# Two adjacency layers woven together: each late sum directly behind its product, the first groups' partial sums returned through TensorE, a fourth pair of buffers, and a finer passage between the layers

## The edit

- The 32 ticks of the passage are laid out anew: the squares and the norms become steps of their own, behind the normalisation, and each later step comes two ticks later than before (turning the tangent three); units of a new panel start two pairs later. Two more units are therefore late ones.
- In the late stage VectorE adds the key of unit n directly behind the product of unit n, and not behind the product of unit n + 1. The third PSUM slot opens four units later.
- The sum of a first panel's last group is no longer added by VectorE. TensorE first multiplies the stored partial sum by the identity into PSUM, the units add to it there, and ScalarE copies it out once.
- Of the four 1 MB ring entries that the late stage takes over from the input features, one becomes a fourth buffer for `chi` and a fourth for `keys`, from unit `LATE0 + 30` on.
- The constants are awaited by TensorE before the second panel only, and by VectorE at pair 2. Evacuations of `acc` in the woven stage come one pair later, ahead of that pair's row sum.

```diff
@@ -32,7 +32,7 @@
 PAIRS = NPAN * PPP
 EARLY = 3
 RING = 7
-EXTRA = 4
+EXTRA = 3
 CB = 3
 KB = 3
 SB = 3
@@ -41,11 +41,12 @@
 
 
 
-(T_EVAC, T_FOLD, T_DEG, T_INV, T_LIN, T_RES, T_STATS, T_STD, T_RSTD, T_X1, T_LOGA, T_LN, T_FAC, T_XT, T_TURN, T_XTT,
- T_PRP, T_PRCR, T_ROWS, T_COPY, T_LOADL) = (0, 0, 1, 2, 3, 4, 5, 6, 7, 8, 9, 10, 11, 12, 13, 14, 15, 16, 16, 17, 19)
-T_LOADX, T_SCALEX = 5, 9
-T_UNITS = 18
-T_OWN = 21
+(T_EVAC, T_FOLD, T_DEG, T_INV, T_LIN, T_RES, T_STATS, T_STD, T_RSTD, T_X1, T_SQ, T_NRM, T_LOGA, T_LN, T_FAC, T_XT,
+ T_TURN, T_XTT, T_PRP, T_PRCR, T_ROWS, T_COPY, T_LOADL) = (0, 0, 1, 2, 3, 4, 5, 6, 7, 8, 9, 10, 11, 12, 13, 14,
+                                                           16, 16, 17, 18, 18, 19, 21)
+T_LOADX, T_SCALEX = 6, 10
+T_UNITS = 20
+T_OWN = 23
 
 
 def early_groups():
@@ -128,7 +129,7 @@
 
 
 
-SLOT_TWO, SLOT_THREE = LATE0, LATE0 + 44
+SLOT_TWO, SLOT_THREE = LATE0, LATE0 + 48
 
 
 def slot_plan():
@@ -171,7 +172,7 @@
     entries, held, count, out = list(range(RING)), {}, {}, []
     for i, (kind, j) in enumerate(kinds):
         if i == late + RING - 1:
-            entries = [RING, RING + 1, RING + 2] + entries + [RING + 3]
+            entries = list(range(RING, RING + EXTRA)) + entries
         e = entries.pop(0)
         entries.append(e)
         count[e] = count.get(e, 0) + 1
@@ -215,16 +216,16 @@
 
     pair_of = {n: g for g, n in UNIT_AT.items()}
     at_pair, at_unit = {}, {}
-    for k, (p, _, _) in enumerate(GROUPS):
-        if p >= EARLY:
+    for k, (p, _, a) in enumerate(GROUPS):
+        if a == NPAN - 1:
             continue
         e = ENDS[k]
-        if e in pair_of and pair_of[e] + 2 < PAIRS:
-            at_pair[pair_of[e] + 2] = k
+        if e in pair_of and pair_of[e] + 3 < PAIRS:
+            at_pair[pair_of[e] + 3] = k
         elif e < N_EARLY:
             at_unit[N_EARLY + 1] = k
         else:
-            at_unit[e + 3] = k
+            at_unit[e + 1] = k
     return at_pair, at_unit
 
 
@@ -236,6 +237,21 @@
     if _a == NPAN - 1:
         ROW_LOAD_AT.setdefault(ROWS_OF[_k][2] + 2, []).append(_k)
 
+
+
+MORE = LATE0 + 30
+
+
+def buffer_of(n, few):
+
+    if n < MORE:
+        return n % few, n - few if n >= few else None
+    k = (n - MORE) % (few + 1)
+    return (few, n - few - 1 if n > MORE else None) if k == 0 else ((MORE + k - 1) % few, n - few - 1)
+
+
+
+LAST_OF_EARLY = {ENDS[k]: k for k, (p, _, a) in enumerate(GROUPS) if p < EARLY and a == NPAN - 1}
 GROUP_OF_FINAL = [max(k for k, (q, _, _) in enumerate(GROUPS) if q == p) for p, _ in FINALS]
 
 
...
@@ -290,6 +306,15 @@
         def entry(e):
 
             return ring[:, e * CH:(e + 1) * CH] if e < RING else xA[:, (e - RING) * CH:(e - RING + 1) * CH]
+
+        def chi(n):
+
+            b, _ = buffer_of(n, CB)
+            return chi_few[:, b, :] if b < CB else xA[:, EXTRA * CH:EXTRA * CH + BP]
+
+        def keys(n):
+            b, _ = buffer_of(n, KB)
+            return keys_few[:, b, :] if b < KB else xA[:, EXTRA * CH + BP:EXTRA * CH + 2 * BP]
 
         def loaded(kind, j):
 
...
@@ -511,11 +534,15 @@
                 act.wait_ge(x1_ready, r + 1)
                 act.dma_start(x1_d[r], res[:, :]).then_inc(x1_out, 16)
 
+            def squares(r):
+
                 act.wait_ge(rows_out, 16 * r)
                 for k in range(TPP):
                     ins = act.activation(xTt[:, k * D:(k + 1) * D], res[:, k * D:(k + 1) * D], ACT.Square,
                                          accum_out=ss[:, k:k + 1])
                 ins.then_inc(ss_ready, 1)
+
+            def norms(r):
                 act.wait_ge(ss_ready, r + 1)
                 act.activation(nrm, ss, ACT.Sqrt).then_inc(nrm_ready, 1)
 
@@ -556,6 +583,10 @@
                     deviation(r)
                 if tick == T_X1:
                     normalise(r)
+                if tick == T_SQ:
+                    squares(r)
+                if tick == T_NRM:
+                    norms(r)
                 if tick == T_LN:
                     logarithm(r)
                 if tick == T_XT:
@@ -570,12 +601,16 @@
 
             def sigmoids(n):
                 k, p, jt = UNIT[n]
-                b, c, _ = rows_of(n)
-                act.wait_ge(l_in[b], 32 * c)
+                row, c, _ = rows_of(n)
+                act.wait_ge(l_in[row], 32 * c)
                 act.wait_ge(prcr_ready, jt // TPP + 1)
-                if n >= CB:
-                    act.wait_ge(k_ready, n - CB + 1)
-                act.activation(chi[:, n % CB, :], scores[:, b, 1, :], ACT.Sigmoid,
+                b, before = buffer_of(n, CB)
+                if before is not None:
+                    act.wait_ge(k_ready, before + 1)
+                elif b == CB:
+                    act.wait_ge(l0_used, PAIRS)
+                    act.wait_ge(res_ready, NPAN)
+                act.activation(chi(n), scores[:, row, 1, :], ACT.Sigmoid,
                                bias=prcr[:, 2 * jt + 1:2 * jt + 2]).then_inc(c_ready, 1)
                 s, before = SLOT_OF_UNIT[n]
                 if before is not None:
...
@@ -605,6 +640,11 @@
                 act.wait_ge(uT_ready, k)
                 act.wait_ge(sq_ready, k)
                 act.activation(uT, outp, ACT.Copy).then_inc(out_evac, 1)
+
+            def evacuate_early_panel(k):
+                p, _, _ = GROUPS[k]
+                act.wait_ge(kt_used, ENDS[k] + 1)
+                act.activation(acc[:, p * BP:(p + 1) * BP], outp, ACT.Copy).then_inc(out_evac, 1)
 
             def copy_turned(k):
                 act.wait_ge(uT_ready, k + 1)
@@ -694,6 +734,8 @@
                         final(k, n - b)
                 for k in ROW_LOAD_AT.get(n, ()):
                     next_rows(k)
+                if n - F_EVAC - 1 in LAST_OF_EARLY:
+                    evacuate_early_panel(LAST_OF_EARLY[n - F_EVAC - 1])
                 sigmoids(n)
             k = NPAN - 1
             evacuate(k)
@@ -828,9 +870,13 @@
             def key(n):
                 dve.wait_ge(m1_ready, n + 1)
                 dve.wait_ge(m2_ready, n + 1)
-                if n >= KB:
-                    dve.wait_ge(kt_used, n - KB + 1)
-                dve.tensor_tensor(out=keys[:, n % KB, :], in0=slots[SLOT_OF_UNIT[n][0]], in1=chi[:, n % CB, :],
+                b, before = buffer_of(n, KB)
+                if before is not None:
+                    dve.wait_ge(kt_used, before + 1)
+                elif b == KB:
+                    dve.wait_ge(l0_used, PAIRS)
+                    dve.wait_ge(res_ready, NPAN)
+                dve.tensor_tensor(out=keys(n), in0=slots[SLOT_OF_UNIT[n][0]], in1=chi(n),
                                   op=ALU.add).then_inc(k_ready, 1)
 
             def evacuate(k):
@@ -917,25 +963,29 @@
                     if i == L_RSTD + 1:
                         final_shift(k)
 
-            dve.wait_ge(const_in, 16 * N_CONST)
-            dve.tensor_scalar(oma[:, :], alph[:, :], -1.0, 1.0, ALU.mult, ALU.add).then_inc(oma_ready, 1)
-            dve.wait_ge(oma_ready, 1)
-            for k in range(TPP):
-                dve.tensor_copy(bpc2[:, 2 * k:2 * k + 2], bpc[:, :]).then_inc(bpc2_ready, 1)
-            dve.wait_ge(bpc2_ready, TPP)
+            def constants():
+                dve.wait_ge(const_in, 16 * N_CONST)
+                dve.tensor_scalar(oma[:, :], alph[:, :], -1.0, 1.0, ALU.mult, ALU.add).then_inc(oma_ready, 1)
+                dve.wait_ge(oma_ready, 1)
+                for k in range(TPP):
+                    dve.tensor_copy(bpc2[:, 2 * k:2 * k + 2], bpc[:, :]).then_inc(bpc2_ready, 1)
+                dve.wait_ge(bpc2_ready, TPP)
+
             for g in range(PAIRS):
                 r, q = divmod(g, PPP)
                 if r > 0 and q == T_EVAC:
                     evacuate_y(r - 1)
                 if g - 1 in UNIT_AT:
                     key(UNIT_AT[g - 1])
+                if g in EVAC_AT_PAIR:
+                    evacuate(EVAC_AT_PAIR[g])
+                if g == 2:
+                    constants()
                 degree_sums(g)
                 if r > 0:
                     passage(r - 1, q)
                 if g in UNIT_AT:
                     first_product(UNIT_AT[g])
-                if g in EVAC_AT_PAIR:
-                    evacuate(EVAC_AT_PAIR[g])
             evacuate_y(NPAN - 1)
             for n in range(N_EARLY, UNITS):
                 if (n - LATE0) % 2 == 0:
@@ -945,11 +995,9 @@
                 if n == N_EARLY and PAIRS - 1 in UNIT_AT:
                     key(n - 1)
                 first_product(n)
-                if n > N_EARLY:
-                    key(n - 1)
+                key(n)
                 if n in EVAC_AT_UNIT:
                     evacuate(EVAC_AT_UNIT[n])
-            key(UNITS - 1)
             k = NPAN - 1
             for i in range(F_STEPS):
                 factor_step(k, i)
@@ -1028,13 +1076,21 @@
 
             def products(n):
                 k, p, jt = UNIT[n]
-                if is_first(n):
+                begins = is_first(n)
```

(27 more changed lines are left out.)

## The computation

```python
# layer 0
A_prime = alpha * adj + (1 - alpha) * I
inv_deg = where(A_prime.sum(axis=1) == 0, 0, 1 / A_prime.sum(axis=1))
x = layernorm(x + relu((inv_deg[:, None] * A_prime @ x) @ W.T + b))        # x is (8192, 128)

# layer 1
xt = logmap0(x)
def dense_att(a, w, b):
    return a * sigmoid((xt @ w[:d])[:, None] + (xt @ w[d:])[None, :] + b)
s = dense_att(adj.T, w_chi, b_chi) @ xt + dense_att(adj, w_par, b_par) @ xt
out = layernorm(x + proj(expmap0(s)))
```

## The kernel as it stood

| what | value |
|---|---|
| median of three executions | 2388.63 us (2384.08 to 2388.79) |
| the profiled execution's own time | 2391.1 us |
| its span in the trace | 2389.3 us |
| TensorE busy | 1979.4 us (83%) |
| VectorE busy | 2002.5 us (84%) |
| ScalarE busy | 1337.8 us (56%) |
| GpSimd busy | 1288.7 us (54%) |
| DMA, mean over the span | 351 GB/s, 839.16 MB |

### Profiler output for the unedited kernel

The page is one execution under the profiler, slowest core; times in us unless marked ns, Lnnn a source line. Parts: engine busy times, 40 slices in busy tenths (PEclk is TensorE's granted clock), DMA queues, the critical chain, the costliest instruction groups (busy, mean ns, idle before and its releaser), DMA issues.

```text
span 2389.3 us, 17481 instructions
## 1 busy us (share of the span) xinstructions
PE 1979.4 (83%) x4640; PEld 837.9 (35%) x4640; DVE 2002.5 (84%) x1902; ACT 1337.8 (56%) x1619; POOL 1288.7 (54%) x544
## 2 busy tenths in 40 slices
PE   7999999999889979989989746777777777767675
PEld 3444444444334434434434312222222222222221
DVE  5667789888788888888879865899999998999995
ACT  0022134433543453344344576898888888888886
POOL 0002125234345344315315546898898988889895
PEclk9999999999999989999999889999999999999998
DMA  9988899899899889879879977999999999999993
GB/s 350 340 295 335 318 334 393 341 341 377 310 349 395 312 309 395 343 282 378 342 290 382 409 275 262 353 409 409 409 371 409 395 385 392 379 409 367 399 382 121
DMA packets 227569, 839.16 MB, mean 351 GB/s; under 512 B 14465, under 2 KB 22913, under 8 KB 227473
## 3 DMA queue, kind: packets, MB, share of 16 engines
q1 hardware_dynamic: 220672, 817.94, 88.9%
q10 hardware_dynamic: 6800, 20.13, 2.3%
HBM read 829.56 MB, written 8.45 MB: 351 GB/s over the span
## 4 chain that ended last, share of the span: by engine, by line
PE 35%; DVE 26%; issue 20%; ACT 11%; POOL 7%; DMA 0%; ACTq 0%; DVEq 0%; POOLq 0%
PE ps L976 25%; DVE keys L833 10%; PE ps L1036 7%; POOL chi L454 6%; DVE ps L826 6%; DVE dsum L735 5%; ACT ps L592 4%; ACT chi L578 3%; ACT L578 1%; ACT res L508 1%; PE ps L992 1%; PE ps L1012 1%; POOL dsum L462 1%; ACT xTt L516 1%; PE ps L985 1%
## 5 line engine op out<-in xcount | busy, mean ns | idle before, releaser
L454 POOL TENSOR_TENSOR chi<-chi,ring 128x1024 f32<-128x1024 f32 x384 | 937.1, 2452 | 865.6 <-ACT chi L578 748.6
L1036 PE MATMUL ps<-keys,xtA 128*128 128x512 f32 x2048 | 1026.5, 629 | 336.2 <-DVE keys L833 300.0
L976 PE MATMUL ps<-ring,xA 128*128 128x512 f32 x2048 | 921.8, 599 | 23.8 <-DMA wr<-in_w_chi 17.0
L592 ACT ACTIVATE ps<-scores,prcr 128x1024 f32<-128x1024 f32 x512 | 566.4, 1106 | 541.7 <-DVE keys L833 539.4
L1036 PEld LDWEIGHTS ps<-keys,xtA 128*128 128x128 f32 x2048 | 377.7, 197 | 949.8 <-issue 904.3
L833 DVE TENSOR_TENSOR keys<-ps,chi 128x1024 f32<-128x1024 f32 x512 | 622.7, 1216 | 35.1 <-POOL chi L454 15.4
L578 ACT ACTIVATE chi<-scores,prcr 128x1024 f32<-128x1024 f32 x512 | 583.7, 1140 | 98.9 <-DVE keys L833 87.1
L735 DVE TENSOR_TENSOR dsum<-dsum,ring 128x2048 f32<-128x2048 f32 x240 | 597.1, 2488 | 28.6 <-DMA ring<-in_g_blk 23.4
L826 DVE TENSOR_TENSOR ps<-ps,ring 128x1024 f32<-128x1024 f32 x386 | 472.8, 1225 | 138.1 <-ACT ps L592 133.0
L976 PEld LDWEIGHTS ps<-ring,xA 128*128 128x128 f32 x2048 | 391.6, 193 | 515.8 <-issue 492.3
L454 POOL TENSOR_TENSOR chi<-chi,xA 128x1024 f32<-128x1024 f32 x128 | 300.9, 2365 | 65.3 <-ACT chi L578 63.4
(11 more groups left out here) (89 smaller groups left out, 513.7 us busy)
## 6 DMA issues: line engine op xcount, KB each, us to landing
ring<-in_g_blk SPq DMA_DIRECT2D x449, 1024.0 KB, 8.4
ring<-in_a_cols SPq DMA_DIRECT2D x192, 1024.0 KB, 10.4
xA<-in_a_cols SPq DMA_DIRECT2D x64, 1024.0 KB, 11.8
xA<-in_g_blk SPq DMA_DIRECT2D x63, 1024.0 KB, 9.5
scores<-plcl_d ACTq DMA_DIRECT2D x22, 512.0 KB, 7.1
xA<-in_x_g SPq DMA_DIRECT2D x16, 256.0 KB, 5.3
yb<-in_xT ACTq DMA_DIRECT2D x8, 512.0 KB, 6.7
x_d<-res ACTq DMA_DIRECT2D x8, 512.0 KB, 7.5
```

The lines of the kernel that those rows point to most:

```text
L454: pool.tensor_tensor(out=chi[:, n % CB, :], in0=chi[:, n % CB, :], in1=half(t, n), op=ALU.mult).then_inc(m2_ready, 1)
L592: act.activation(slots[s], scores[:, b, 0, :], ACT.Sigmoid, bias=prcr[:, 2 * jt:2 * jt + 1]).then_inc(p_ready, 1)
L976: ins = pe.matmul(Y[:, h * BANK:(h + 1) * BANK], xA[:, tile * D:(tile + 1) * D], t[:, tt * BP + h * BANK:tt * BP + (h + 1) * BANK], start= ...
L1036: ins = pe.matmul(outp[:, h * BANK:(h + 1) * BANK], xtA[:, jt * D:(jt + 1) * D], keys[:, n % KB, h * BANK:(h + 1) * BANK], start=is_first( ...
```

## A guess before measuring

The prediction took DMA to bound the steady late stage, TensorE the woven stage, and waits the first late units. Gains of 32, 28, 5 and 0 to 5 us sum to 65 to 70: 2322 us, 8 in 10 between 2285 and 2362.

## Measured

Faster: a run takes 4.9% less time than it did.

The changed kernel takes 2270.01 us (median of four executions) against 2388.11 us: 0.9507 of the time before, with a 95% interval of 0.9488 to 0.9526, or 118 us less. 66 us were forecast, and the time lies 15 us under the low end of the range of 2285 to 2362 us.

A forecast was written before the change was run, and what follows sets the result against it.

The forecast's parts named there:

- The loop over two PSUM slots: First late units: key, sigmoid and product in a row, 3.5 us a unit, become 2.5 us; 32 us gained.
- a deduction for DMA and passage: First late units: up to 50 us lowered to 32, as DMA can't pass its rate and the passage stays.
- The rest of the late stage is at the DMA's limit: Late stage after its first units: fourth buffers, one ring entry less and sums moved to TensorE give about 0 to 5 us.
- The woven stage: TensorE sets the pace; 15 us a panel lost before the tangent's turning; 6 us gained in each of five, 28 in all.
- the one move that the forecast named: Woven panels: the turning of the tangent comes three pairs later; 6 us taken in each of five panels.
- The constants: Kernel start: TensorE waits 17.0 us for constants; the first tiles should land earlier, 5 us gained.
- The feared stop of VectorE for GpSimd: Late units: VectorE waits for GpSimd's product, 0.15 us at 350 units, 50 us; slower by over 0.2%: 0.04.
- Three terms: The gains taken for the first late units (32 us), the woven panels (28 us) and the constants at the start (5 us).
- the fourth: The gain taken for the rest of the late stage, held to be at the DMA's limit: about 0 to 5 us.

## Afterwards

### Why the direction was right and the size was wrong

The kernel got 118 us faster, 66 us were forecast. The main cause of the 118 us is the order of VectorE's late sums: put alone into the kernel before, the key (VectorE's sum of the two weighted tiles of a unit, a 128 x 1024 piece of layer 1) directly behind its own product took it from 2387.23 to 2323.83 us, 63 us, and the changed kernel with the old order took 2310.14 us instead of 2270.01. Second is the finer and later passage, the small steps that turn a finished panel into inputs of layer 1: 26 us alone by the medians, 44 us in the woven panels of which 8 are given back at once. Third are the constants, which only the first panel feels: it ends 9.7 us sooner, and the passage alone brought 1.1 us of that.

- **The loop over two PSUM slots: right in mechanism, 9 us too small.** The forecast read 3.5 us a unit from key, sigmoid and product in a row, 2.5 us with the new order (over 44 units that is 44 us, not the 50 us written), and took 32 us after a deduction for DMA and passage. The timeline has 3.60 us between two keys before and 2.40 us with the new order alone. The 47 units from 157 to 204 gained 41.2 us in the changed kernel (191.6 to 150.4 us) and 37.1 us by the order alone. The deduction was too large. With the order undone in the changed kernel, the stretch took 194.5 us.
- **"The rest of the late stage is at the DMA's limit": this step failed.** It gave 0 to 5 us to a stretch that gained 30.3. The forecast took 180 us with 408 GB/s for the whole stage; from 1600 to 2200 us the kernel before moved only 393 GB/s. It also took the 71 GpSimd instructions of those 180 us for 71 units of 2.54 us; 69 keys end there, one per 2.61 us, and over keys 260 to 511 one takes 2.78 us (696.7 us for 251). From 1600 to 2200 us ScalarE waited 67.1 us for keys to give back a `chi` buffer (the SBUF buffer of the first sigmoid) and GpSimd 70.6 us behind it. The new order alone brought 406 GB/s and 671.3 us instead of 696.7 for the keys 260 to 511, the four buffers with the old order brought 407 GB/s and 672.1 us. Either gives 25 of the 30 us, and the changed kernel with three buffers takes 2269.13 us, so the fourth buffers bring nothing on top of the order.
- **The woven stage: 28 us forecast, 47.6 us measured.** The forecast named VectorE's waits in order for ScalarE's coarse steps, read 15 us lost per panel, and had 6 us for each of five panels, which would be 30 and not 28. The passage alone gives 44.1 us in panels 2 to 8, 11.4 us in each of the last two. Three parts add up: turning the tangent later with later unit starts 17.3 us, letting VectorE ask for ScalarE's results later 10.3 us, and splitting ScalarE's long tick 16.5 us; each was found from one trace, in a stretch where the same code differed by up to 4.4 us. Turning the tangent later, the one move that the forecast named, left the kernel's time as it was when it was put in alone (2386.01 against 2388.45 us), as two thirds of its gain were lost again behind the last panel. ScalarE's long tick was read half: VectorE's longest wait in the later panels, 6.56 us, is not for the passage's own result but for the sigmoid of the next unit, which stands behind that tick on ScalarE. The Trainium skill, "PSUM — Partial Sum Buffer", section "Engine vs sequencer instructions", states that the queues of ScalarE, VectorE and GpSimd are strict FIFO; by that rule a long step delays work it has nothing to do with, and the trace agrees with this 6.56 us.
- **The constants: 5 us forecast.** TensorE's first product starts at 8.25 us instead of 16.96, 8.7 us sooner, when its tiles land.
- **A cost that was left out.** Two more units are late ones, and the passage alone loses 8 us between the end of panel 8 and key 157; the changed kernel loses 5.0 us there.
- **The feared stop of VectorE for GpSimd didn't come.** The forecast priced it at 0.15 us in each of 350 units, 50 us. From 1500 us to the end of the changed kernel its keys waited 2.8 us in all for the `chi` products, 11 times (3.6 us with those in the fourth buffer). The waits view of the changed kernel:

```profile
DVE keys L879 <- POOL chi L477: 2.8, 11, 0.3
...
DVE xA L879 <- POOL xA L477: 0.8, 3, 0.3
```

Three terms were set low (32 us of the up to 50, 6 of the 15 us a panel, 5 of the 17 us waited for constants) and the fourth rested on a misreading, so a range set evenly around their sum missed a result in which each came out larger. What isn't isolated: order alone (63 us), passage alone (26 to 36 us) and the first panel (9.7 us) leave 9 to 19 of the 118 us to the sums added by TensorE, the new place of the evacuations and the parts working together. None of these was run alone, nor were the constants.

### What to carry to other kernels

Where one engine makes two steps on each of a few buffers, look in the timeline at how long a buffer is held: work for the next item between the two steps costs nothing on that engine, but with two buffers it cost 1.2 us of every 3.6 us, and with three it still held the stream at 393 instead of 406 GB/s. Before a stage is called limited by DMA, compare its own windows with the highest rate that the kernel reaches, over the whole stage and not over its best part; and count units by the instruction that each unit has once, not by all that an engine did. In a woven stage, keep a side task's steps on an engine that works in order shorter than the slack of the stream's next step behind it, and count the table loads in.

### What the runs showed of the hardware

- Every way to speed up the steady late stage ended at the same rate with 1 MB loads on one core: 406 or 407 GB/s from 1600 to 2200 us, and no slice of a page above 410 GB/s. The Trainium skill, "DMA: Bandwidth & Descriptors", section "Specifications", gives about 358 GB/s per core from HBM, a stack's rate divided by its two cores, and 435 GB/s for the ports into SBUF. The measured rate lies between the two; one core runs here, and the share of two doesn't bound it.
- A load of ScalarE's table takes 1.28 us in all traces (62 loads in every kernel). The Trainium skill, "ScalarE: Activation LUTs", section "What ACT_TABLE_LOAD costs", has about 1283 ns for the load, and about 2.66 us for a whole switch with a drain. In the kernel with the later ticks but without the split, the small root stands between two loads, and the second load (1019.42) starts 0.02 us after the root ends (1019.19 and 0.21); the sigmoid follows it 0.02 us later. No drain of that size shows, and the measurement decides.
- VectorE's row sum takes 2.29 us in the median of 240, and up to 4.2 us in the kernel before and 4.3 us in the changed one. The long ones stand beside work of GpSimd: the 156 and 161 row sums with no GpSimd instruction beside them took at most 2.30 us. Both kernels show it alike, so it explains none of the difference.
